# Routing with bf16 one-hots, two digits for a node's number, and fetches indexed by the order itself

**Profile.** How to read it: one execution, slowest core, us unless ns; L and a number is a source line. 1 busy time by engine, 2 the same in 40 slices (tenths; PEclk the granted TensorE clock), 3 DMA queues, 4 the chain that set the end, 5 groups by cost and what they waited for, 6 DMA issues and landing times.

```text
span 945.5 us, 20088 instructions
## 1 busy us (share of the span) xinstructions
PE 817.1 (86%) x7529; PEld 509.9 (54%) x7530; DVE 539.3 (57%) x1041; ACT 353.9 (37%) x780; POOL 485.8 (51%) x539
## 2 busy tenths in 40 slices
PE   1996888887887799999998998999999647999995
PEld 0473555454554344454453465655655346888885
DVE  6698898879795443545636366656464451333332
ACT  1554755563663254444433431343344301111110
POOL 5004777777777677777766664444100003454452
PEclk9998999999997799999999997999999957999998
DMA  9046666666656996555655554687528204544520
GB/s 229 18 126 171 163 163 164 163 164 160 164 163 164 256 285 162 158 161 162 160 141 147 139 146 137 202 271 235 160 85 255 76 0 131 167 135 142 163 75 1
DMA packets 62416, 145.74 MB, mean 154 GB/s; under 512 B 12597, under 2 KB 34441, under 8 KB 62203
## 3 DMA queue, kind: packets, MB, share of 16 engines
q0 software_dynamic: 32768, 103.58, 39.4%
q1 hardware_dynamic: 29562, 40.99, 14.9%
HBM read 125.35 MB, written 25.14 MB: 159 GB/s over the span
## 4 chain that ended last, share of the span: by engine, by line
PE 49%; issue 21%; POOL 14%; DVE 8%; DMA 6%; ACT 1%; DVEq 0%; POOLq 0%; SPq 0%; ACTq 0%
POOL rows L526 14%; PE pairsum L1574 7%; PE bank L1292 6%; PE pairsum L1400 5%; PE bank L1410 5%; PE pairsum L1498 5%; DMA hs<-hidden,ix 4%; PE bank L1446 3%; PE bank L1297 2%; PE bank L1564 2%; PE bank L1420 2%; PE bank L1430 1%; PE bank L1437 1%; PE bank L1421 1%; DMA rows<-table,src_sb 1%
## 5 line engine op out<-in xcount | busy, mean ns | idle before, releaser
L526 POOL DMA_INDIRECT rows<-table,src_sb x416 | 400.7, 963 | 252.5 <-issue 113.1
L1292 PE MATMUL bank<-onehot,rows 128*128 128x72 bf16 x1968 | 94.1, 201 | 31.9 <-DMA rows<-table,src_sb 13.7
L1574 PE MATMUL pairsum<-Wd_sb,hsT 128*128 x512 | 118.4, 385 | 0.3
L1292 PEld LDWEIGHTS bank<-onehot,rows 128*128 128x128 bf16 x1968 | 79.8, 101 | 61.9 <-issue 41.5
L947 DVE TENSOR_TENSOR kkx<-bank,kd 125x4096 f32<-125x4096 f32 x25 | 110.4, 4415 | 0.2 <-ACT kd L624 0.2
L1574 PEld LDWEIGHTS pairsum<-Wd_sb,hsT 128*128 128x128 f32 x512 | 95.7, 192 | 15.3 <-issue 3.0
L1498 PE MATMUL pairsum<-W_sb,dxs 128*125 128x512 f32 x200 | 96.8, 612 | 0.0
L687 ACT ACTIVATE Fb<-pairsum 128x1000 f32<-128x1000 f32 (+1 forms) x56 | 48.2, 912 | 84.0 <-PE pairsum L1400 84.0
L733 ACT ACTIVATE hsT<-bank 128x512 f32<-128x512 f32 x32 | 19.1, 597 | 159.5 <-PE bank L1564 159.5
L687 ACT ACTIVATE Fa<-pairsum 128x1000 f32<-128x1000 f32 (+1 forms) x56 | 48.2, 912 | 62.8 <-PE pairsum L1400 62.8
L1215 DVE TENSOR_TENSOR t<-pairsum,bd_bc 128x256 f32<-128x256 f32 x32 | 13.6, 425 | 91.8 <-PE pairsum L1574 91.8
(11 more groups left out here) (264 smaller groups left out, 1390.6 us busy)
## 6 DMA issues: line engine op xcount, KB each, us to landing
hidden<-h SPq DMA_DIRECT2D x25, 448.0 KB
Wd_sb<-in_Wd SPq DMA_DIRECT2D x8, 1024.0 KB
rows<-table,src_sb POOLq DMA_INDIRECT x416
table<-tb_all SPq DMA_DIRECT2D x12, 346.5 KB
x_all<-in_x SPq DMA_DIRECT2D x5, 560.0 KB
mixo<-in_x SPq DMA_DIRECT2D x5, 560.0 KB
hidden<-mixo SPq DMA_DIRECT2D x25, 112.0 KB
hidden<-h SPq DMA_DIRECT2D x25, 52.0 KB
```

The source lines that it names most:

```text
L526: pool.indirect_dma_start(out=rows[:, v // 4 % 2, m % SLOTS, :], out_offset=None, in_=table, in_offset=bass.IndirectOffsetOnAxis(ap=src_sb ...
L1292: pe.matmul(into[:, EP * c:EP * c + WIN], rows[:, b, j, low * C + 128 * c:low * C + 128 * c + 128], onehot[:, b, j, 0:WIN], start=(j == 0 ...
L1574: ins = pe.matmul(B[2 + b % 2][:, 0:C], hsT[:, b % 2, k // 4, 128 * (k % 4):128 * (k % 4) + 128], Wd_sb[:, k, ds(col, C)], start=(k == 0), ...
```

**Starting point.**

- median of 3 runs: 945.17 us
- profiled execution: 947.26 us
- its span: 945.5 us
- TensorE busy, of the span: 817.1 us, 86%
- VectorE busy, of the span: 539.3 us, 57%
- GpSimd busy, of the span: 485.8 us, 51%
- granted TensorE clock 755 to 780 us: 0.50
- granted TensorE clock 790 to 945 us: 0.97

**Reference program.**

```python
H = jax.nn.gelu(xf @ W1 + b1, approximate=False)      # 3125 x 1024
probs = jax.nn.softmax((H @ Wg + bg) / TEMP, axis=-1) # 3125 x 8
assign = jnp.argmax(probs, axis=-1)
out = jnp.zeros_like(xf)
for e in range(Wd.shape[0]):
    y = H @ Wd[e] + bd[e]
    sel = (assign == e)[:, None]
    out = out + jnp.where(sel, probs[:, e:e + 1] * y, 0.0)
return out.reshape(orig_shape)
```

**Patch.** The choice of the expert compares the shifted logits instead of their exponentials, and is written ahead of the exponentials' use. Choice, counting matrices and one-hots are bf16. A node's number goes through the matmuls as two digits (tile and partition), and the probability as three bf16 parts, in a second group of 25 matmuls into another bank. One scan over all experts and tiles replaces a copy and eight scans; the starts of the experts are then worked out from differences of its ends. The low one-hot is made in three pieces, with a signal after each. The order is signalled as soon as it is there, and the probabilities' sums follow it. GpSimd's fetches and scatters are written out, 32 of each, and take a column of `order_i` as index, without the copy to `ix`. `PART` is 128, so `PARTS` is 1 and `ST` stays 32.

```diff
+PART = 128
+PARTS = 128 // PART
+RUNS = (N + NE * (PART - 1)) // PART
-ST = (N + NE * 127) // 128
+ST = -(-RUNS // PARTS)
...
-            link(pool.iota(iota8i[:, :], pattern=[[1, NE]], base=0, channel_multiplier=0))
+            link(pool.iota(iota8i[:, :], pattern=[[1, NE]], base=-NE, channel_multiplier=0))
...
-            link(pool.iota(node_i[:, :], pattern=[[P, T]], base=-NOBODY, channel_multiplier=1))
-            link(pool.tensor_copy(node_f[:, :], node_i[:, :]))
+            link(pool.iota(part_at_i[:, :], pattern=[[PART, ST * PARTS]], base=0, channel_multiplier=0))
+            link(pool.tensor_copy(part_at[:, :], part_at_i[:, :]))
+            link(pool.iota(node_i[:, :], pattern=[[1, T]], base=-T_BASE, channel_multiplier=0))
+            link(pool.tensor_copy(digits[:, 0, :], node_i[:, :]))
...
-            def fetch(s, b, i):
+            def fetch(s):
                 pool.wait_ge(e_o.sem, e_o.ago(s, 4))
-                pool.wait_ge(e_scd.sem, e_scd.ago(s, 8))
-                gate()
-                pool.tensor_copy(ix[:, b:b + 1], order_i[:, ds(s, 1)]).then_inc(e_ix.sem, 1)
-                pool.wait_ge(e_ix.sem, e_ix.done(s))
-                gate()
-                pool.indirect_dma_start(out=hsb[b % 4][:, :], out_offset=None, in_=hidden,
-                                        in_offset=bass.IndirectOffsetOnAxis(ap=ix[:, b:b + 1], axis=0),
-                                        bounds_check=N - 1, oob_is_err=False).then_inc(hs_in[b % 4], 16)
-            def put(s, b, i):
+                pool.indirect_dma_start(out=hsb[s % 4][:, :], out_offset=None, in_=hidden,
+                                        in_offset=bass.IndirectOffsetOnAxis(ap=order_i[:, s:s + 1], axis=0),
+                                        bounds_check=N - 1, oob_is_err=False).then_inc(hs_in[s % 4], 16)
+            def put(s):
                 pool.wait_ge(e_o.sem, e_o.done(s))
-                gate()
-                pool.indirect_dma_start(out=out, out_offset=bass.IndirectOffsetOnAxis(ap=ix[:, b:b + 1], axis=0),
-                                        in_=so[:, b % 2, :], in_offset=None, bounds_check=N - 1,
-                                        oob_is_err=False).then_inc(out_done[b % 4], 16)
-            pipeline(pool, ST, 8, (fetch, 3), (put, 0))
+                pool.indirect_dma_start(out=out, out_offset=bass.IndirectOffsetOnAxis(ap=order_i[:, s:s + 1], axis=0),
+                                        in_=so[:, s % 2, :], in_offset=None, bounds_check=N - 1,
+                                        oob_is_err=False).then_inc(out_done[s % 4], 16)
+            for s in range(-3, ST):
+                if s + 3 < ST:
+                    fetch(s + 3)
+                if s >= 0:
+                    put(s)
...
             link(dve.tensor_reduce(r_e[:, :], lg_all[:, :, :], AX.X, ALU.max))
             link(dve.tensor_tensor(r_a[:, :, :], lg_all[:, :, :], over(r_e[:, :], P, 0, [[1, T], [0, NE]]), ALU.subtract))
             dve.sem_inc(r_shifted, 1)
+            link(dve.scalar_tensor_tensor(r_b[:, :, :], r_a[:, :, :], -2.0 ** -25, over(iota8[:, :], P, 0, [[0, T], [1, NE]]),
+                                          ALU.is_ge, ALU.mult))
+            link(dve.tensor_reduce(r_e[:, :], r_b[:, :, :], AX.X, ALU.min))
+            link(dve.tensor_tensor(chosen[:, :, :], r_b[:, :, :], over(r_e[:, :], P, 0, [[1, T], [0, NE]]), ALU.is_equal))
+            dve.sem_inc(r_chosen, 1)
             dve.wait_ge(logits_exp, 1)
             link(dve.tensor_reduce(r_e[:, :], ex[:, :, :], AX.X, ALU.add))
             link(dve.reciprocal(prob[:, :], r_e[:, :]))
-            link(dve.tensor_scalar(r_a[:, :, :], ex[:, :, :], 1.0, -8.0, ALU.is_ge, ALU.mult))
-            link(dve.tensor_tensor(r_b[:, :, :], r_a[:, :, :], over(iota8[:, :], P, 0, [[0, T], [1, NE]]), ALU.add))
-            link(dve.tensor_reduce(r_e[:, :], r_b[:, :, :], AX.X, ALU.min))
-            link(dve.tensor_tensor(r_a[:, :, :], r_b[:, :, :], over(r_e[:, :], P, 0, [[1, T], [0, NE]]), ALU.is_equal))
-            dve.sem_inc(r_chosen, 1)
+            link(dve.tensor_copy(prob_parts[:, 0, :], prob[:, :]))
+            link(dve.tensor_tensor(prob_left[:, :], prob[:, :], prob_parts[:, 0, :], ALU.subtract))
+            link(dve.tensor_copy(prob_parts[:, 1, :], prob_left[:, :]))
+            link(dve.tensor_tensor(prob_parts[:, 2, :], prob_left[:, :], prob_parts[:, 1, :], ALU.subtract))
             dve.wait_ge(r_counts, 1)
-            link(dve.tensor_copy(r_c[:, :, :], over(B[3][:, :], P, 0, [[1, NE], [NE, T]])))
-            for e in range(NE):
-                link(dve.tensor_tensor_scan(r_d[:, e, :], rones[:, 0:T], r_c[:, e, :], 0.0, ALU.mult, ALU.add))
-            link(dve.tensor_scalar(r_g[:, :], over(r_d[:, :, :], P, T - 1, [[T, NE]]), 127.0, None, ALU.add))
-            link(dve.tensor_scalar(r_g[:, :], r_g[:, :], 7, 7, ALU.arith_shift_right, ALU.arith_shift_left))
-            link(dve.tensor_copy(r_f[:, :], r_g[:, :]))
-            link(dve.tensor_tensor_scan(r_h[:, :], rones[:, 0:NE], r_f[:, :], 0.0, ALU.mult, ALU.add))
-            link(dve.tensor_tensor(r_f[:, :], r_h[:, :], r_f[:, :], ALU.subtract))
-            link(dve.tensor_tensor(r_c[:, :, :], r_d[:, :, :], r_c[:, :, :], ALU.subtract))
+            link(dve.tensor_tensor_scan(r_d[:, :, :].rearrange("p e t -> p (e t)"), over(rones[:, :], P, 0, [[0, NE * T]]),
+                                        B[3][0:P, 0:NE * T], 0.0, ALU.mult, ALU.add))
+            link(dve.tensor_tensor(r_c[:, :, :], r_d[:, :, :], over(B[3][:, :], P, 0, [[T, NE], [1, T]]), ALU.subtract))
+            ends = over(r_d[:, :, :], P, T - 1, [[T, NE]])
+            link(dve.tensor_copy(r_f[:, 0:1], r_d[:, 0, T - 1:T]))
+            link(dve.tensor_tensor(r_f[:, 1:NE], over(r_d[:, :, :], P, 2 * T - 1, [[T, NE - 1]]),
+                                   over(r_d[:, :, :], P, T - 1, [[T, NE - 1]]), ALU.subtract))
+            link(dve.tensor_scalar(r_g[:, :], r_f[:, :], float(PART - 1), None, ALU.add))
+            shift = PART.bit_length() - 1
+            link(dve.tensor_scalar(r_g[:, :], r_g[:, :], shift, shift, ALU.arith_shift_right, ALU.arith_shift_left))
+            link(dve.tensor_tensor(r_f[:, :], r_g[:, :], r_f[:, :], ALU.subtract))
+            link(dve.tensor_tensor_scan(r_s[:, :], rones[:, 0:NE], r_f[:, :], 0.0, ALU.mult, ALU.add))
+            link(dve.tensor_tensor(r_f[:, :], r_s[:, :], r_f[:, :], ALU.subtract))
+            link(dve.tensor_tensor(r_c[:, :, :], r_c[:, :, :], over(r_f[:, :], P, 0, [[1, NE], [0, T]]), ALU.add))
             link(dve.tensor_tensor(r_b[:, :, :], over(B[2][:, :], P, 0, [[NE, T], [1, NE]]),
                                    over(r_c[:, :, :], P, 0, [[1, T], [T, NE]]), ALU.add))
-            link(dve.tensor_tensor(r_b[:, :, :], r_b[:, :, :], over(r_f[:, :], P, 0, [[0, T], [1, NE]]), ALU.add))
-            link(dve.tensor_tensor(r_b[:, :, :], r_b[:, :, :], r_a[:, :, :], ALU.mult))
+            link(dve.tensor_tensor(r_b[:, :, :], r_b[:, :, :], chosen[:, :, :], ALU.mult))
             link(dve.tensor_reduce(r_e[:, :], r_b[:, :, :], AX.X, ALU.add))
             link(dve.tensor_copy(slot_i[:, :], r_e[:, :]))
-            link(dve.tensor_scalar(slot_i[:, :], slot_i[:, :], 7, None, ALU.arith_shift_right))
-            link(dve.tensor_copy(slot_hi[:, :], slot_i[:, :]))
-            link(dve.scalar_tensor_tensor(slot_lo[:, :], slot_hi[:, :], -128.0, r_e[:, :], ALU.mult, ALU.add))
+            link(dve.tensor_scalar(hi_i[:, :], slot_i[:, :], 7, None, ALU.arith_shift_right))
+            link(dve.tensor_copy(slot_hi[:, :], hi_i[:, :]))
+            link(dve.tensor_scalar(lo_i[:, :], slot_i[:, :], 127, None, ALU.bitwise_and))
+            link(dve.tensor_copy(slot_lo[:, :], lo_i[:, :]))
             dve.wait_ge(d_hout.sem, d_hout.done(T - 1))
-            dve.tensor_tensor(is_hi[:, :, :], over(iota_bf[:, :], P, 0, [[0, T], [1, ST]]),
-                              over(slot_hi[:, :], P, 0, [[1, T], [0, ST]]), ALU.is_equal)
-            link(dve.tensor_tensor(is_lo[:, :, :], over(iota_bf[:, :], P, 0, [[0, T], [1, 128]]),
-                                   over(slot_lo[:, :], P, 0, [[1, T], [0, 128]]), ALU.is_equal))
-            for c, value in enumerate((node_f, prob)):
-                ins = dve.tensor_tensor(spread[:, :, c, :], is_hi[:, :, :], over(value[:, :], P, 0, [[1, T], [0, ST]]), ALU.mult)
-            ins.then_inc(r_spread, 1)
-            link(dve.tensor_tensor(ev32[:, :, :], over(s128[:, :], 1, 0, [[1, ST], [0, NE]]),
-                                   over(r_h[:, :], 1, 0, [[0, ST], [1, NE]]), ALU.is_ge))
+            link(dve.tensor_tensor(is_hi[:, :, :], over(iota_bf[:, :], P, 0, [[0, T], [1, ST]]),
+                                   over(slot_hi[:, :], P, 0, [[1, T], [0, ST]]), ALU.is_equal))
+            for c in range(2):
+                dve.tensor_tensor(spread[:, :, c, :], is_hi[:, :, :], over(digits[:, c, :], P, 0, [[1, T], [0, ST]]), ALU.mult)
```

(117 more changed lines are left out.)

**Predicted.** The prediction took a chain of small steps as the bound: routing, in which TensorE waits, then the loop of 32 expert tiles. Sum: 945.2 - 10.3 (routing) - 6 (loop) - 1 (TensorE cold for less long) = 928 us, range 922 to 934.5.

**Outcome.** Change in run time: -1.4%.

The changed kernel takes 931.24 us, the median of 4 runs (928.64 to 931.68), beside 944.44 us for the kernel before: a ratio of 0.9861 with a 95% interval of 0.9833 to 0.9889, while the medians differ by 13.2 us. One run of the kernel before, of 1576.81 us, was disturbed: the ratio leaves it out, the median holds it (943.72 us without it). The profiled executions are 947.26 us before and 931.68 us after, their spans 945.5 and 929.8 us.

What follows compares the result with a forecast made beforehand.

Steps and rivals of the forecast that it cites:

- The routing: Nodes to experts, TensorE waiting: slots about 2.5 us earlier, the order about 9.5 us, the first fetch 10.3 us.
- extra small steps: Routing, before the slots are known: the change's extra small operations were to cost some 0.7 us.
- One-hots keep their time in bf16: Routing, VectorE: one-hots keep about their time, the wide one 3.48 us before, since a broadcast operand stays.
- The loop: 32 expert tiles: without the index copy TensorE sets the pace, 0.28 us over some 25 tiles; 6 us taken, at most 7.
- a small gap: Loop: written-out fetches may keep a small gap, so 6 us was taken of at most 7.
- The way to no gain: Loop: back-to-back fetches share DMA engines and land later, rounds 2 us longer, 17 us taken back, about 950 us; slower 0.02.
- a TensorE that is cold for less long: A separate term of the sum: TensorE cold for less long, 1 us gained.
- the index copy: Between order and first fetch: the copy and its wait of 0.87 us go, making the first fetch 10.3 us earlier.

**Why the prediction was right.**

The prediction was 928 us with a range of 922 to 934.5; 931.24 us was measured, a ratio of 0.9861 (0.9833 to 0.9889), faster by less than 2%. The cause is two waits that fell away: the 9.93 us in which VectorE waited for float32 products in the routing, and a copy of the index on GpSimd, which with its wait put 0.68 us into every round of the loop of expert tiles.

**The routing, forecast 10.3 us, measured 10.2 us** (last logits to the first fetch, 31.39 us before and 21.19 after). The forecast had the slots known 2.5 us earlier, through one scan in place of a copy and eight and a choice that no longer waits for the exponential, less 0.7 us for extra small steps: it was 2.60 us, and the traces divide it so: 1.37 us until the choice reaches TensorE, 1.83 us from there to the end of the scans, less 0.60 us from there to the slots. No run took these steps by themselves. The forecast had the bf16 products end while VectorE was still at other work, so that the order stood behind VectorE's own steps: TensorE ended at 766.80 us and VectorE came to the order at 770.15 us, without a wait, where before it had waited 9.93 us. With the one-hots put back to float32 (and with them one column for the probability and one group of products), that wait came back with 7.42 us, the first fetch came 5.9 us later, some 4.8 of them through the products' type, and the kernel took 938.09 us. With the one-hot made in one piece, so that no product overlapped it, the time was 931.37 us: the element type did it, not the overlap.

**One-hots keep their time in bf16.** The forecast took this from the operand that is broadcast. The low one-hot in one piece took 3.49 us with operands and output in bf16 and 3.48 us before, with one float32 operand and a float32 output. The Trainium skill, "VectorE: DVE Perf Modes", section "What auto-detection actually checks", says that the two-source double rate needs every tensor to be 16-bit with a step of one element. The trace agrees: the broadcast operand's step is zero and 3.49 us for 3200 elements is the float32 rate. No run here has the same operation without a broadcast operand.

**The loop, forecast 6 us, measured 5.8 us** (second to thirty-first product, 132.70 us to 126.93). The forecast read from the chain that three tiles made one round through fetch, product, output, scatter and next fetch, at 4.62 us a tile, and that without the copy TensorE would set the pace at 4.33 (a difference of 0.29 us, which the forecast has as 0.28). With the new fetches alone, on the old routing, the loop went at 4.33 us a tile and the kernel took 939.14 us. Mis-sized was what in the round cost how much: all of the 1.07 us between scatter and fetch was put down to the copy and its waits, with "a small gap" left open. With the copy put back into the written-out fetches 0.99 us remained, the stretch was still 1.84 us shorter than before, and the kernel took 936.05 us. So the copy with its wait is 0.68 us, a fetch keeps 0.31 us of its own, and 0.09 us at the fetch and 0.08 us ahead of the scatter went with the rest of the change; the old kernel's fetches outside its loop had that 0.09 us too, so it points to the dropped `gate()` steps, semaphore increments ahead of each transfer, and not to the loop form. The sum held because TensorE's 4.33 us caps it from below.

**The way to no gain did not come.** It was that fetches issued back to back would land later and lengthen each round by 2 us, to about 950 us in all. The second fetch did take longer to land (6.38 us, 5.83 before), but the first turn of a fetched tile began 4.84 us after its fetch, 4.90 before, and the median landing of all 32 fetches was 4.6 us (4.7 before).

**What was too large.** The forecast gave 1 us to a TensorE that is cold for less long: from the first fetch to the second product it was 0.46 us. It gave the index copy 0.8 us between order and first fetch: it was 0.43 us, because a fetch without a copy still began 0.94 us after the order was signalled, as a scatter began 0.89 us after the output that it waits for; right behind a scatter, a fetch began 0.31 us after its end on GpSimd. The order itself, 9.8 us sooner instead of 9.5, made that good.

And the sum: 17.3 us forecast, 16.5 us from the last logits to the end of the two profiled spans, 13.2 us by the medians. The prediction put the stretch ahead of the last logits at nothing; by these figures the missing 3 us lie there, though the profiled executions show only 0.83 us of them. The profiled execution of the kernel before took longer than its median (947.26 us against 944.44). The added set-up on GpSimd, run alone in the kernel before, had a ratio of 1.0007 (0.9993 to 1.002). The last logits come anywhere from 748.0 to 753.1 us, in kernels with the old routing and with the new, but in all four kernels with the new routing the times gain 3.3 to 4.4 us less than the stretches behind the last logits, in the two others 1.2 and 1.5 us. So some 2 us of cost in the new routing's kernel are likely; where they arise stays open.

**What to carry to other kernels.**

A small copy on the path of a loop costs its hand-over more than itself: here 0.20 us of copy and some 0.5 us of waiting, once in every round of three tiles. When the chain of waits comes back to a transfer every few tiles, count the tiles of one round and divide; the gain ends where the busiest engine's own period takes over. And after a wait has been removed, look at what stands next in the same engine's order: here VectorE's products for the probabilities and the experts' table, some 4 us that no fetch needs. Moving them behind the order could give at most the 3.3 us by which TensorE was done sooner; it was not tried.

**What had not been expected of the hardware.**

- At the same granted clock of 0.50, the lower of its two levels (1.2 GHz), 25 float32 products of 64 columns took 10.9 us (437 ns each, as two instructions in the trace) and 25 bf16 products 1.52 us (61 ns each, in the run with the one-hot in one piece), a factor of 7; 25 float32 products of 96 columns, in the run with float32 one-hots, took 10.98 us, so columns hardly counted there.
- A scan of 200 elements read from PSUM took 0.57 us, eight of 25 elements 1.92 us with their gaps.
- In the run with float32 one-hots the granted clock was 1.00 from 789 us, 4 us after the first tile was turned; in the changed kernel it was still 0.50 nearly six microseconds after (776.32 to 782) and in the kernel before 0.53 between 791 and 793 us, with the first turn at 785.75. The first product took 3.62 us there, 4.53 us in the changed kernel, so that run got back 1.4 us between its first fetch and second product. TensorE had been busy 10.98 of the 12 us from 767 to 779 us at a granted 0.50, then idle for 6.6 us. Why the clock rose sooner was not tried.

Windows of the run with float32 one-hots (from:to us, length, busy us of TensorE, of its weight loads, VectorE, ScalarE and GpSimd with their instructions, granted clock, share of the DMA engines, GB/s):

```profile
773.00:779.00 6.00, 5.60 (x27) 5.36 (x26) 0.33 (x2) 0.00 (x0) 0.00 (x0) 0.50 0.00 0
...
789.00:791.00 2.00, 2.00 (x12) 1.79 (x11) 0.54 (x1) 0.60 (x1) 0.00 (x0) 1.00 0.29 117
```

and of the changed kernel, where the clock comes later after the first turn (776.32 us here, 785.23 us above):

```profile
780.00:782.00 2.00, 2.00 (x9) 1.82 (x8) 0.69 (x1) 0.60 (x1) 0.00 (x0) 0.50 0.24 96
782.00:784.00 2.00, 2.00 (x9) 1.70 (x8) 0.00 (x0) 0.00 (x0) 0.00 (x0) 0.79 0.00 0
```
